# Attention in two value jobs of eight heads each, two heads to 32 rows of a bank, with the jobs on other steps

**Profile.** The page is one execution under the profiler, slowest core; times in us unless marked ns, Lnnn a source line. Parts: engine busy times, 40 slices in busy tenths (PEclk is TensorE's granted clock), DMA queues, the critical chain, the costliest instruction groups (busy, mean ns, idle before and its releaser), DMA issues.

```text
span 1799.2 us, 45414 instructions
## 1 busy us (share of the span) xinstructions
PE 1392.8 (77%) x14409; PEld 854.5 (47%) x14409; DVE 1305.3 (73%) x3854; ACT 1085.3 (60%) x2558; POOL 1013.2 (56%) x1416
## 2 busy tenths in 40 slices
PE   1788887788888878887898888988798779865331
PEld 1344443455455444544565555555455545544331
DVE  5688996788777886789788887879778767633312
ACT  1488775667667765667677666766666556632212
POOL 1223336533666776476757776467656782686543
PEclk9999997899899998899999999989999899987656
DMA  4676663576667766667567565756667666556553
GB/s 104 163 178 150 148 151 105 138 165 157 164 161 173 166 164 164 155 164 166 152 167 172 142 171 143 183 143 163 163 164 181 170 166 167 150 143 189 171 155 105
DMA packets 447672, 283.04 MB, mean 157 GB/s; under 512 B 33772, under 2 KB 436750, under 8 KB 447438
## 3 DMA queue, kind: packets, MB, share of 16 engines
q1 hardware_dynamic: 412334, 237.12, 53.6%
q0 software_dynamic: 16384, 33.59, 6.6%
q10 hardware_dynamic: 18720, 9.44, 1.8%
HBM read 171.75 MB, written 108.18 MB: 156 GB/s over the span
## 4 chain that ended last, share of the span: by engine, by line
PE 26%; POOL 22%; DVE 20%; issue 18%; DMA 4%; SPq 3%; ACT 3%; another core or an unknown queue 3%; POOLq 0%; DVEq 0%; ACTq 0%
DVE mx L1657 9%; POOL slot_dram L696 6%; PE ps_job L1109 6%; POOL y_in L717 5%; PE ps_s L1243 4%; PE ps_q L1082 2%; DMA h_blk<-slot_dram 2%; POOL ln_rs L662 2%; PE ps_q L1065 2%; POOL qk_part L743 2%; POOL qk_rest L739 1%; PE ps_job L1216 1%; PE ps_q L1097 1%; PE ps_st L1249 1%
## 5 line engine op out<-in xcount | busy, mean ns | idle before, releaser
L1657 DVE TENSOR_REDUCE mx<-ps_s 128x2 f32<-128x512 f32 x1024 | 657.8, 684 | 142.8 <-PE ps_s L1243 119.0
L894 ACT ACTIVATE prob<-ps_st 128x512 f32<-128x512 f32 x1024 | 559.2, 596 | 160.6 <-PE ps_st L1249 91.9
L1243 PE MATMUL ps_s<-k_stk,q_stk 51*128 51x256 bf16 x2048 | 366.4, 285 | 125.5 <-DVE mx L1657 47.6
L1249 PE MATMUL ps_st<-q_stk,k_stk 53*128 53x256 bf16 x2048 | 361.2, 284 | 6.1 <-ACT prob L894 5.4
L1109 PE MATMUL ps_job<-prob,v_ext 128*32 128x256 f32 x4096 | 303.4, 414 | 62.8 <-issue 23.8
L1243 PEld LDWEIGHTS ps_s<-k_stk,q_stk 51*128 51x128 bf16 x2048 | 143.3, 96 | 326.0 <-DVE mx L1657 156.3
L696 POOL DMA_INDIRECT slot_dram<-h_row,slot x256 | 255.8, 999 | 70.9 <-issue 65.1
L717 POOL DMA_INDIRECT y_in<-y_dram,slot x224 | 222.9, 995 | 94.4 <-issue 51.9
L836 ACT ACTIVATE o_sb<-ps_job 128x256 f32<-128x256 f32 x256 | 97.2, 380 | 224.0 <-PE ps_job L1109 188.6
L1109 PEld LDWEIGHTS ps_job<-prob,v_ext 128*32 128x32 f32 x4096 | 119.8, 115 | 174.2 <-issue 66.0
L739 POOL TENSOR_TENSOR qk_rest<-qk_f,qk_part 128x512 f32<-128x512 f32 x64 | 74.3, 1162 | 178.9 <-ACT qk_part L927 177.7
(11 more groups left out here) (206 smaller groups left out, 2670.3 us busy)
## 6 DMA issues: line engine op xcount, KB each, us to landing
w_q<-in_we SPq DMA_DIRECT2D x376, 128.0 KB
h_blk<-slot_dram SPq DMA_DIRECT2D x50, 512.0 KB
part_dram<-qk_part SPq DMA_DIRECT2D x128, 192.0 KB
q_stk<-part_dram SPq DMA_DIRECT2D x128, 192.0 KB
k_stk<-part_dram SPq DMA_DIRECT2D x128, 192.0 KB
y_dram<-y_sb SPq DMA_DIRECT2D x46, 512.0 KB
part_dram<-qk_part SPq DMA_DIRECT2D x128, 128.0 KB
mod_in<-row_dram SPq DMA_DIRECT2D x64, 192.0 KB
```

The lines of the kernel that those rows point to most:

```text
L894: sc.activation(prob[:, (k ^ 1) % 8, :], ps_st[k % 2][:], ACT.Exp).then_inc(exp_done, 1)
L1243: mm = pe.matmul(ps_s[j % 2][:, t * S:(t + 1) * S], q_stk[us.tri][r0:r0 + R_BIAS, hp, t * P:(t + 1) * P], k_stk[us.tri][r0:r0 + R_BIAS, hp ...
L1249: mm = pe.matmul(ps_st[k % 2][:, t * S:(t + 1) * S], k_stk[ut.tri][r1:r1 + R_MAX, hp, t * P:(t + 1) * P], q_stk[ut.tri][r1:r1 + R_MAX, hp, ...
L1657: dve.tensor_reduce(mx[:, hp // 4, :, 4 * par + hp % 4], ps_s[j % 2][:].rearrange("p (t s) -> p t s", s=S), AX_X, ALU.max).then_inc(max_do ...
```

**Old kernel.**

| | before |
|---|---|
| median of 3 runs | 1794.85 us (1790.54 to 1798.75) |
| profiled execution, its time | 1801.19 us |
| its span in the trace | 1799.2 us |
| TensorE (PE) busy | 1392.8 us, 77% |
| VectorE (DVE) busy | 1305.3 us, 73% |
| ScalarE (ACT) busy | 1085.3 us, 60% |
| GpSimd (POOL) busy | 1013.2 us, 56% |
| value matmuls, line 1109, 4096 records | 303.4 us, mean 414 ns |
| transposes of o_sb, line 1117, 512 | 82.4 us, mean 284 ns |
| copies to o_sb, line 836, 256 | 97.2 us, mean 380 ns |

**Task.**

```python
h = _layernorm(x) * (1 + ca) + sa
scores = einsum('bhqd,bhkd->bhqk', q, k) / sqrt(8)     # layer 0 adds slopes[h] * (key - query)
attn = softmax(scores, axis=-1)
ctx = einsum('bhqk,bhkd->bhqd', attn, v)
x = x + ga * (ctx.transpose(0, 2, 1, 3).reshape(b, s, hid) @ Wo.T + bo)
h = _layernorm(x) * (1 + cb) + sb
x = x + gb * experts(h)                                # best 2 of 16 experts; layer 1 adds a shared one
```

**Modification.** A value job now sums eight heads in place of four. Two heads share 32 rows of the bank: v_ext of one has its eight values and its ones in the first 16 columns, that of the other in the last 16, zeros elsewhere, and both accumulate. The two halves of outputs are so copied twice instead of four times, transposed by four transposes in one job instead of eight in two, and normalised by two VectorE operations instead of four. The weights are put in another order on the host. The ring prob has 12 heads instead of 8. The numbers behind the names in JOBS are steps after the unit's first; the key is that number modulo 16.

```diff
+PROBS = 12
-JOBS = {0: [("av0", 32, 0)], 1: [("sh1", 81, 0)], 2: [("o_t1", 50, 0)], 4: [("av1", 36, 0)],
-        5: [("h_t", -27, 0), ("ctx_t", 53, S)], 6: [("max_t1", 22, 0), ("h2_t", 70, S)],
-        7: [("rank", 87, 0), ("owner", 103, P), ("sh_dn", 87, S)], 8: [("av2", 40, 0)], 9: [("qk", -23, 0)],
-        10: [("wo", 58, 0), ("router", 74, S)], 11: [("sh0", 75, 0)], 12: [("av3", 44, 0)],
-        14: [("max_t0", 14, 0), ("v", 14, S)], 15: [("o_t0", 47, 0)]}
+JOBS = {0: [("sh1", 80, 0)], 3: [("h_t", -29, 0), ("ctx_t", 51, S)], 4: [("av0", 36, 0)], 6: [("max_t1", 22, 0), ("h2_t", 70, S)],
+        7: [("rank", 87, 0), ("owner", 103, P), ("sh_dn", 87, S)], 9: [("qk", -23, 0)],
+        10: [("wo", 58, 0), ("router", 74, S)], 11: [("sh0", 75, 0)], 12: [("av1", 44, 0)],
+        14: [("max_t0", 14, 0), ("v", 14, S)], 15: [("o_t", 47, 0)]}
...
-        prob = sb("prob", [P, 8, 2 * S])
-        o_sb = [sb(f"o_sb{i}", [P, H // 4, S]) for i in range(2)]
+        prob = sb("prob", [P, PROBS, 2 * S])
+        o_sb = [sb(f"o_sb{i}", [P, 2, S]) for i in range(2)]
...
-                    if k >= 8:
-                        sc.wait_ge(av_mm, u.count(4, (k - 8) // 4 + 1))
-                    elif u.has(1):
-                        sc.wait_ge(av_mm, u.count(4, (k + 8) // 4 - 3))
-                    sc.activation(prob[:, (k ^ 1) % 8, :], ps_st[k % 2][:], ACT.Exp).then_inc(exp_done, 1)
+                    head = u.no * H + (k ^ 1)
+                    if head >= PROBS:
+                        sc.wait_ge(av_mm, (head - PROBS) // 8 + 1)
+                    sc.activation(prob[:, head % PROBS, :], ps_st[k % 2][:], ACT.Exp).then_inc(exp_done, 1)
...
-                    sc.activation(v_ext[u.par][:, :, :, 0:DH],
-                                  ps_job[BANK["v"]][:, S:2 * S].rearrange("p (t h d) -> p t h d", t=TT, h=H),
+                    sc.activation(v_ext[u.par][:].rearrange("p t (s b) (c w) -> p (t s) (b c) w", b=2, w=VW // 2)[:, :, 0::3, 0:DH],
+                                  ps_job[BANK["v"]][:, S:2 * S].rearrange("p (s b d) -> p s b d", b=2, d=DH),
                                   ACT.Copy).then_inc(v_ok, 1)
...
-            def probs_values(u, g):
-                pe.wait_ge(exp_done, u.count(16, 4 * g + 4))
-                if g == 0:
+            def probs_values(u, r):
+                pe.wait_ge(exp_done, u.count(16, 8 * r + 8))
+                if r == 0:
                     pe.wait_ge(v_ok, u.count(1, 1))
-                for kt in range(TT):
-                    for i in range(4):
-                        h = 4 * g + i
-                        mm = pe.matmul(columns(f"av{g}")[32 * i:32 * i + 32, 0:S], v_ext[u.par][:, kt, h, :],
-                                       prob[:, h % 8, kt * S:(kt + 1) * S], start=kt == 0,
-                                       stop=kt == TT - 1, skip_group_check=True)
+                for b in range(2):
+                    for kt in range(TT):
+                        for i in range(4):
+                            mm = pe.matmul(columns(f"av{r}")[32 * i:32 * i + 32, 0:S], v_ext[u.par][:, kt, 8 * r + 2 * i + b, :],
+                                           prob[:, (u.no * H + 8 * r + 4 * b + i) % PROBS, kt * S:(kt + 1) * S],
+                                           start=b == 0 and kt == 0, stop=b == 1 and kt == TT - 1, skip_group_check=True)
                 mm.then_inc(av_mm, 1)
-            def out_transpose(u, t):
-                pe.wait_ge(o_ok, u.count(4, 4))
-                for g in range(H // 4):
-                    mm = pe.transpose(columns(f"o_t{t}")[:, g * P:(g + 1) * P], o_sb[u.par][:, g, t * P:(t + 1) * P], ident[:])
+            def out_transpose(u):
+                pe.wait_ge(o_ok, u.count(2, 2))
+                for t in range(TT):
+                    for r in range(2):
+                        mm = pe.transpose(columns("o_t")[:, (2 * t + r) * P:(2 * t + r + 1) * P],
+                                          o_sb[u.par][:, r, t * P:(t + 1) * P], ident[:])
                 mm.then_inc(ot_mm, 1)
...
-                o = ps_job[BANK[f"o_t{t}"]][:].rearrange("p (h v) -> p h v", v=VW)
-                dve.reciprocal(den_r[:, t, :].rearrange("p (h o) -> p h o", o=1), o[:, :, DH:DH + 1]).then_inc(ctx_norm, 1)
+                o = ps_job[BANK["o_t"]][:].rearrange("p (h w) -> p h w", w=VW // 2)
+                den = den_r[:].rearrange("p (h o) -> p h o", o=1)
+                dve.reciprocal(den, o[:, :, DH:DH + 1]).then_inc(ctx_norm, 1)
...
-                dve.tensor_tensor(ctx_sb[:, t, :].rearrange("p (h d) -> p h d", d=DH), o[:, :, 0:DH],
-                                  den_r[:, t, :].rearrange("p (h o) -> p h o", o=1).broadcast_to([P, H, DH]), ALU.mult)\
-                   .then_inc(ctx_norm, 1)
+                dve.tensor_tensor(ctx_sb[:].rearrange("p t (h d) -> p (t h) d", d=DH), o[:, :, 0:DH],
+                                  den.broadcast_to([P, TT * H, DH]), ALU.mult).then_inc(ctx_norm, 1)
```

More of the change, by code:

```diff
@@ L243, in build @@
         mx_t = [sb(f"mx_t{i}", [2 * H // 2, S], BF16) for i in range(2)]
-        prob = sb("prob", [P, 8, 2 * S])
-        o_sb = [sb(f"o_sb{i}", [P, H // 4, S]) for i in range(2)]
-        den_r = sb("den_r", [P, TT, H])
+        prob = sb("prob", [P, PROBS, 2 * S])
+        o_sb = [sb(f"o_sb{i}", [P, 2, S]) for i in range(2)]
+        den_r = sb("den_r", [P, TT * H])
         ctx_sb = sb("ctx_sb", [P, TT, D])
@@ L314, in build @@
         ali = o_sb[0][0:H, 1, :]
-        ali_rest = o_sb[0][0:H, 2:4, :]
+        ali_rest = sb("ali_rest", [H, 2, S])[:]
         ali_part = sb("ali_part", [H, 3, S], BF16)[:]
         b_in = o_sb[1][0:E, 0, :]
-        b_rest = o_sb[1][0:E, 1:3, :]
+        b_rest = sb("b_rest", [E, 2, EW])[:]
         b_part = sb("b_part", [E, 3, EW], BF16)
@@ L340, in build @@
         bov_mm, bov_ok, bo_stored, bo_back = sem("bov_mm"), sem("bov_ok"), sem("bo_stored"), sem("bo_back")
-        zeros_in = sem("zeros_in")
+        zeros_in, v_clear = sem("zeros_in"), sem("v_clear")
         slots_clear = [sem(f"slots_clear{i}") for i in range(3)]
@@ L551, in quad_weights @@
                     if q.before_buf is None:
-                        sp.wait_ge(av_mm, 4 * UNITS)
+                        sp.wait_ge(av_mm, 2 * UNITS)
                     elif q.before_buf >= 0:
@@ L830, in take_h, with take_o @@
                               bias=mod[u.layer][:, 0, u.batch:u.batch + 1]).then_inc(h_ok, 1)
[L832 to L836, removed]
+            def take_o(u, r):
+                sc.wait_ge(av_mm, u.count(2, r + 1))
+                if r == 0 and u.has(2):
+                    sc.wait_ge(ot_mm, u.count(1, -1))
+                sc.activation(o_sb[u.par][:, r, :], ps_job[BANK[f"av{r}"]][:, 0:S], ACT.Copy).then_inc(o_ok, 1)
             def take_qk(u):
@@ L855, in take_blocks @@
                 if q.tail and q.lane and q.nth == 0:
-                    sc.wait_ge(av_mm, 4 * UNITS)
+                    sc.wait_ge(av_mm, 2 * UNITS)
                 n = QB // 2 * P
@@ L889, in exponentials @@
                     sc.wait_ge(st_mm, u.count(16, k + 1))
-                    if k >= 8:
-                        sc.wait_ge(av_mm, u.count(4, (k - 8) // 4 + 1))
-                    elif u.has(1):
-                        sc.wait_ge(av_mm, u.count(4, (k + 8) // 4 - 3))
-                    sc.activation(prob[:, (k ^ 1) % 8, :], ps_st[k % 2][:], ACT.Exp).then_inc(exp_done, 1)
+                    head = u.no * H + (k ^ 1)
+                    if head >= PROBS:
+                        sc.wait_ge(av_mm, (head - PROBS) // 8 + 1)
+                    sc.activation(prob[:, head % PROBS, :], ps_st[k % 2][:], ACT.Exp).then_inc(exp_done, 1)
             def rest(step):
-                for g in range(H // 4):
-                    u = at(step, AT[f"av{g}"])
+                for r in range(2):
+                    u = at(step, AT[f"av{r}"])
                     if u:
-                        take_o(u, g)
+                        take_o(u, r)
                 for half in range(2):
@@ L939, in rest @@
                     if u.has(2):
-                        sc.wait_ge(av_mm, u.count(4, -4))
+                        sc.wait_ge(av_mm, u.count(2, -2))
                     if u.no < 2:
                         sc.wait_ge(dve_const, 5)
-                    sc.activation(v_ext[u.par][:, :, :, 0:DH],
-                                  ps_job[BANK["v"]][:, S:2 * S].rearrange("p (t h d) -> p t h d", t=TT, h=H),
+                    sc.activation(v_ext[u.par][:].rearrange("p t (s b) (c w) -> p (t s) (b c) w", b=2, w=VW // 2)[:, :, 0::3, 0:DH],
+                                  ps_job[BANK["v"]][:, S:2 * S].rearrange("p (s b d) -> p s b d", b=2, d=DH),
                                   ACT.Copy).then_inc(v_ok, 1)
@@ L1024, in taken @@
                 return {"h_t": (h_ok, u.no + 1), "max_t0": (mxt_ok, u.count(2, 1)), "max_t1": (mxt_ok, u.count(2, 2)),
```

(76 more changed lines are left out.)

**Outcome.** Slower: a run takes 1.6% more time than it did.

The changed kernel is slower: 1826.21 us median of 9 runs (1822.79 to 1837.92), the kernel before 1798.23 us (10 runs, with those beside it). The ratio is 1.0163, 95% interval 1.0134 to 1.0192.

A forecast was written before the change was run, and what follows sets the result against it. It took TensorE and VectorE, pacing each other through two score banks, as the bound; TensorE's savings of 1.1 us a unit made a 70 us ceiling, half of it, 35 us, taken as gain: 1760 us, between 1730 and 1796.

The forecast's parts named there:

- No single engine binds, TensorE and VectorE pace each other: Mid-run, TensorE busy 163 to 171 us of each 200, VectorE 156 to 167; each waits for the other through two score banks.
- the sum that followed: Per unit, about 0.6 us of TensorE work plus 0.5 us of its idle time go, together 1.1 us.
- The work that goes: Per unit: four of eight transposes of o_sb, two of four copies, two VectorE operations and three job boundaries.
- the wait for ctx_sb ahead of the value jobs: TensorE's idle time until ctx_sb frees the next job's bank, 18.9 us in 50 units; most should go.
- the wait for issue there: TensorE's idle time for issue before the value jobs, 20.1 us in 50 units; half should go.
- the normalisation: VectorE's work per unit, from twice 0.25 plus 0.29 us to about 0.75 us, saving 0.3 us.
- 19 us were forecast: VectorE's gain over the whole run, from 0.3 us a unit.
- Half of TensorE's ceiling of 70 us taken as time, 35 us: TensorE's 1.1 us a unit over 64 units, halved because VectorE, nearly as full, gains only 0.3 us a unit.
- The way to the other side: Value jobs of 2.1 us starve VectorE and ScalarE, layer 0's empty pair stalls TensorE: 0.4 us a unit lost; slower, chance 0.12.

**Why the prediction was wrong.**

**The main cause.** The change gathers four value jobs of 1.07 us into two of 1.93 us at full clock, and in layer 0 it leaves a pair of steps with no job for TensorE. The gathering alone, on the kernel before with all other work and steps as they were (and room for 12 heads of probabilities, which it needs), took 1855.4 us, 2.84% above before. TensorE, VectorE and ScalarE meet at every pair of steps, since each of two score banks must be read before it is filled again, so that a pair lasts at least as long as its busiest engine. With the jobs gathered and nothing else changed, the emptied pair of layer 0 became 0.23 us shorter and the pair that took its job, which has two more jobs in that kernel, 1.13 us longer: in the first VectorE and ScalarE still had their work (in the changed kernel 2.42 and 2.53 us of a pair of 2.74), in the second TensorE was the last. The other gathering, out of a pair that keeps another job, cost nothing (0.70 us shorter, 0.62 longer). The busy time of the busiest engine, added up over the eight pairs of a unit of layer 0, is 19.5 us before, 20.0 in the changed kernel and 21.2 with the gathering alone; the unit took 21.85, 22.30 and 23.26 us. With the first value job of layer 0 cut in two again, half of it back in the empty pair, the changed kernel took 1805.0 us, 1.0013 of before (0.9981 to 1.0045) against 1.0163.

**No single engine binds, TensorE and VectorE pace each other: right.** It was a reason against the sum that followed, which counted TensorE's savings as time.

**The work that goes: nearly right in every size.** Four transposes in one job instead of eight in two, mean 273 ns; the wait for ctx_sb ahead of the value jobs, forecast to go, went; the wait for issue there, forecast to halve, went from 20.1 to 13.4 us; all idle time ahead of those jobs fell from 55.8 to 21.7 us in 1200; the normalisation was put at 0.75 us and took 0.33 + 0.43 us. But VectorE as a whole was busy only 1.1 us less, where 19 us were forecast.

**Half of TensorE's ceiling of 70 us taken as time, 35 us: the step that failed.** It added up TensorE's savings over a unit and took a half of them as time saved. Two kernels weigh them: the changed one with all its moved jobs back on their old steps has the saved work, the kernel before with its value jobs gathered has not, and they took 1854.3 and 1855.4 us. In that layout the saved work gave no gain that could be measured, with intervals that leave room for about a point, and more half clock in the first (181 us of units 4 to 31 against 140). The idle time, in the changed kernel, went from the value jobs to the scores, 93.5 to 121.7 us in the 1200, and VectorE's wait for scores from 119 to 157 us in all.

**The new steps were a gain, and not forecast.** Moving h_t and ctx_t from the pair of the long value job into the thin pair ahead of it (and sh1 by one step) took the kernel from 1.0292 to 1.0163 of before (1854.3 and 1826.2 us).

**The way to the other side, long pairs that starve VectorE and ScalarE and an empty one in which TensorE waits, 1820 us: this is what happened.** The mechanism was named in the right words, and given a chance of 0.12. TensorE's wait before the scores grew more for ScalarE (29.0 to 47.1 us in the 1200) than for the maxima (32.2 to 42.4). The size, a net 0.4 us a unit over 64 units, is in part luck: in layer 0 it was 22.30 against 21.85 us a unit, but in layer 1 25.52 against 25.50. The table of jobs was enough to weigh it better: it shows a pair of layer 0 with no job at all, and that neither VectorE nor ScalarE was relieved there.

**The clock was not in the prediction.** After idle gaps in the thin pairs TensorE ran at 1.2 GHz for 157 us of units 4 to 31, against 85 us before, and the long value job behind such a gap took 3.27 us in one unit instead of 1.93. Four useless matmuls a unit of layer 0 in the empty pair brought this to 105 us and the time from 1.0163 to 1.0061 of before (1826.2 and 1813.6 us); with gathered jobs alone they brought 1855.4 to 1835.8 us. In the kernel before, in its thinnest pair, they brought 1802.5 to 1795.1 us as well. So half clock costs time in all three, 1.0 points in the two with long value jobs and 0.6 in the one without; that the change made this cost larger is likely from the 157 us but not shown by the times. It is hardly all of the cost: with gathered jobs and useless matmuls layer 0 had less half clock than before (79 us) and took 22.33 us a unit. The Trainium skill, in "TensorE: Matmul & The Clock Gate", Part 1, says of the clock that "the default state is throttled, and activity releases the throttle"; the granted clock in layer 0, which went 0.93, 0.87 and with the useless work 0.92, agrees.

**VectorE lost half of its saving again.** Six operations that make h_mid took about 2 us instead of 0.35 in the changed kernel, each until GpSimd was done with one operation, 10 us in all; before, none did. Four of the six are in layer 1, where three of them would be 0.23 us a unit in units 34 to 55, so layer 1 may have gained a little without them. They are not the main cause: the changed kernel with its first value job cut in two has them as well and is level with before, the kernel before with its value jobs gathered has none and is 2.84% slower. No run removes them, so what they cost is not known; 10 us is the most that their own time can give. The change shifts when VectorE comes to h_mid, and so what GpSimd does meanwhile; that this is why they appear is argued only.

**What stays open.** How the loss divides between the clock and the bare waiting: by the useless matmuls the clock's share of the difference is 0.4 of 1.6 points, with intervals as wide as that, and those matmuls cost something themselves. In layer 1 no job was cut in two; that its saved work is lost to the long pair there too is argued from its trace alone (in units 34 to 55 pair 4,5 went from 3.24 to 4.00 us, pair 2,3 from 3.88 to 2.90). The profiled executions differ by 19 us and the medians by 28, so not all of the difference was seen in a trace.

**What to carry to other kernels.**

Where engines hand work to each other at every step, the time goes with the sum over steps of the slowest engine in each, more than with any engine's total; write the busy times down step by step and count a saving only where its engine is the last. Joining two jobs into one needs less synchronisation and can still lose: ask what the step that is left empty can shrink to (here by 0.23 us when a job of 1.07 left it empty, by 0.70 where another job stayed), and what the other engines lack while the long job runs. Before a layout is given up, cut the joined job in two and keep the saving in the rest.

**What the runs showed of the hardware.**

Useless work can make a kernel faster: four bf16 matmuls a unit of layer 0 took the kernel before from 1802.5 to 1795.1 us (0.9941, 0.9913 to 0.9969), while its granted clock between 116 and 740 us rose from 0.93 to 0.96. What they cost TensorE, in the changed kernel and the same stretch, is the row of their group, 29.7 us for 28 units:

```profile
L1280 PE MATMUL ps_job<-ones_b 128*128 128x512 bf16 x112 | 29.7, 388 | 3.3 <-ACT v_ext L945 2.5
```

A VectorE operation of 0.35 us took 1.97 to 2.20 us six times in the changed kernel. Each time it ran until 0.16 us after GpSimd had ended an operation of 1.28 us on 128x512 floats, while maxima of VectorE beside the same GpSimd operation took their usual 0.68 us.

And a busy share hides the half clock: PE was busy 516 of 624 us after and 519 before, though in the changed kernel a quarter of that stretch (157 us) ran at half clock, where the same work takes longer.
